# Pairwise bilinear products: plain fp32 matmuls in two row groups of 64, one batch tile at a time, larger output chunks

**Profile.** The page is one execution under the profiler, slowest core; times in us unless marked ns, Lnnn a source line. Parts: engine busy times, 40 slices in busy tenths (PEclk is TensorE's granted clock), DMA queues, the critical chain, the costliest instruction groups (busy, mean ns, idle before and its releaser), DMA issues.

```text
span 770.3 us, 11694 instructions
## 1 busy us (share of the span) xinstructions
PE 658.9 (86%) x3672; PEld 561.5 (73%) x3672; DVE 518.9 (67%) x531; ACT 365.2 (47%) x675; POOL 294.0 (38%) x242
## 2 busy tenths in 40 slices
PE   6887879799897999978996989969999798998885
PEld 5676769687686777867785767857678676876775
DVE  2554569577675777757784777757777686776774
ACT  7999935324462345523462334623356233542343
POOL 4445412234343335334351434423443443532442
PEclk9999989989998999989998999999999999999998
DMA  7988899999999999999998999999999999989999
GB/s 260 332 315 294 307 341 404 361 389 360 362 398 374 385 402 391 369 395 395 398 389 324 369 399 387 400 377 375 399 386 379 405 401 399 379 337 399 380 363 352
DMA packets 85842, 285.66 MB, mean 371 GB/s; under 512 B 5280, under 2 KB 7840, under 8 KB 84000
## 3 DMA queue, kind: packets, MB, share of 16 engines
q1 hardware_dynamic: 81904, 277.89, 93.3%
q10 hardware_dynamic: 3888, 7.08, 2.8%
HBM read 24.90 MB, written 260.05 MB: 370 GB/s over the span
## 4 chain that ended last, share of the span: by engine, by line
DMA 38%; PE 26%; issue 10%; ACT 9%; DVE 8%; POOL 7%; SPq 0%; DVEq 0%; POOLq 0%; ACTq 0%
DMA out_dram<-out_chunk 38%; PE proj L332 19%; DVE out_chunk L515 8%; PE turned L285 8%; ACT w_split L373 5%; POOL out_chunk L471 5%; POOL n_split L462 2%; ACT out_chunk L405 2%; ACT v L364 1%; ACT n_split L389 1%; SPq L263 0%; DMA v<-w_dram 0%; ACT s_split L399 0%; DVEq L509 0%; POOL v L453 0%
## 5 line engine op out<-in xcount | busy, mean ns | idle before, releaser
L515 DVE TENSOR_TENSOR out_chunk<-proj,v 128x896 f32<-128x896 f32 (+6 forms) x531 | 518.9, 1014 | 244.5 <-PE proj L332 124.0
L332 PE MATMUL proj<-w_split,s_split 128*128 128x448 f32 (+5 forms) x2432 | 569.6, 374 | 71.2 <-DVE out_chunk L515 67.0
L332 PEld LDWEIGHTS proj<-w_split,s_split 128*128 128x128 f32 x2432 | 420.5, 193 | 141.1 <-DVE out_chunk L515 59.1
L471 POOL TENSOR_TENSOR out_chunk<-out_chunk,v 128x1024 f32<-128x1024 f32 (+3 forms) x77 | 163.2, 2119 | 335.7 <-DVE out_chunk L515 335.7
L399 ACT CAST s_split<-turned 128x512 fp32r<-128x512 f32 x248 | 145.9, 588 | 265.3 <-PE turned L285 260.2
L285 PE MATMUL turned<-identity,n_split 128*128 128x128 f32 x992 | 153.1, 279 | 22.7 <-ACT w_split L373 9.1
L285 PEld LDWEIGHTS turned<-identity,n_split 128*128 128x128 f32 x992 | 123.0, 143 | 41.3 <-issue 14.5
L405 ACT COPY out_chunk<-proj 128x1024 f32<-128x1024 f32 (+3 forms) x77 | 69.9, 908 | 122.6 <-DMA out_dram<-out_chunk 94.2
L462 POOL TENSOR_TENSOR n_split<-v,n_split 128x256 fp32r<-128x256 f32 x128 | 93.8, 735 | 80.9 <-ACT n_split L389 80.9
L389 ACT CAST n_split<-v 128x256 fp32r<-128x256 f32 x256 | 91.5, 409 | 0.0
L373 ACT CAST w_split<-turned 128x512 fp32r<-128x512 f32 x62 | 65.3, 1174 | 5.7 <-PE turned L285 5.3
## 6 DMA issues: line engine op xcount, KB each, us to landing
out_dram<-out_chunk SPq DMA_DIRECT2D x88, 896.0 KB, 6.3
out_dram<-out_chunk SPq DMA_DIRECT2D x56, 960.0 KB, 6.8
out_dram<-out_chunk SPq DMA_DIRECT2D x48, 1024.0 KB, 5.7
out_dram<-out_chunk SPq DMA_DIRECT2D x48, 768.0 KB, 6.3
out_dram<-out_chunk SPq DMA_DIRECT2D x32, 832.0 KB, 6.3
v<-emb_dram SPq DMA_DIRECT2D x7, 2048.0 KB, 10.1
v<-w_dram ACTq DMA_DIRECT2D x27, 256.0 KB, 3.5
out_dram<-out_chunk SPq DMA_DIRECT2D x8, 704.0 KB, 6.0
```

The costliest lines, as they stand in the source:

```text
L332: last = pe.matmul(proj[:, g % UNITS, t, at:at + n * D], s_split[:, field % S_RING, order * TILES + t, :], w_split[:, cols(pair, n)], star ...
L471: nc.gpsimd.tensor_tensor(chunk, chunk, v[b][:, :, cols(j, n)], ALU.mult).then_inc(relief_ready, 1)
L515: last = nc.vector.tensor_tensor(out_chunk[:, c % OUT_RING, :, to:to + n * D], proj[:, g % UNITS, :, at:at + n * D], v[b][:, :, cols(j, n) ...
```

**Timings so far.**

| | before |
|---|---|
| median of 3 runs | 772.68 us |
| span of the profiled execution | 770.3 us |
| PE, DVE, ACT, POOL busy | 658.9, 518.9, 365.2, 294.0 us |
| moved by DMA | 285.66 MB, mean 371 GB/s |
| chain that ended last: stores | 38% |
| DVE waiting for a store, 150 to 700 us | 100.6 us |
| mean granted TensorE clock | 0.968 of 2.4 GHz |

**Reference program.**

```python
# feature_emb: (2048, 32, 64) fp32    W: (496, 64, 64) fp32    out: (2048, 496, 64) fp32
v_i = feature_emb[:, idx_i, :]
v_j = feature_emb[:, idx_j, :]
proj = jnp.einsum('bpd,ped->bpe', v_i, W)
return proj * v_j
```

**Modification.** The operands are no longer split. The even output columns' weights lie on partitions 0 to 63 and the odd ones' on 64 to 127; the turned fields lie on both halves, shifted by one field between them (a cleared field of padding stands ahead of v). Each step is two fp32 matmuls over 64 rows, one in each row group, that write half the columns each to a PSUM bank of its own. A step has up to 16 pairs, a batch tile 42 steps; eight fields are turned at a time. VectorE joins even and odd columns by writing with a stride of two. Ten steps of a tile (one in four) go to ScalarE and GpSimd. Output chunks are 8 a tile, about 62 pairs each; 20 stages take the first parts of W.

```diff
-TILES = 2
-N_RING = 2
-T_RING = 2
-RELIEF_EVERY = 6
-OUT_PAIRS = 16
-W_STAGES = 4
+HALF = 64
+TURNED = 8
+W_STAGES = 20
+CHUNKS = 8
+RELIEF_EVERY = 4
 OUT_RING = 4
...
-        w_split = sb("w_split", [P, NP * D], F32R)
-        v = [sb(f"v{b}", [P, TILES, F * D]) for b in range(2)]
-        n_split = sb("n_split", [P, N_RING, TILES, 2, 3 * D], F32R)
-        s_split = sb("s_split", [P, S_RING, 2 * TILES, P], F32R)
-        out_chunk = sb("out_chunk", [P, OUT_RING, TILES, OUT_PAIRS * D])
+        w_turned = sb("w_turned", [P, NP * HD])
+        v = [sb(f"v{b}", [P, D + F * D]) for b in range(2)]
+        s_turned = sb("s_turned", [P, S_RING, TURNED, P])
+        out_chunk = sb("out_chunk", [P, OUT_RING, OUT_PAIRS * D])
+        w_stage = sb("w_stage", [P, W_STAGES, W_ROWS * D])
-        proj = ctx.enter_context(nc.psum_tensor("proj", [P, UNITS, TILES, BANK], F32))
-        turned = ctx.enter_context(nc.psum_tensor("turned", [P, T_RING, TURNS, P], F32))
+        proj = ctx.enter_context(nc.psum_tensor("proj", [P, UNITS, 2, BANK], F32))
+        turned = ctx.enter_context(nc.psum_tensor("turned", [P, 2, BANK], F32))
...
+                for k in range(TURNED):
+                    for half in range(2):
+                        batch = slice(half * HALF, (half + 1) * HALF)
+                        last = pe.transpose(turned[:, half, k * HALF:(k + 1) * HALF],
+                                            v[b][batch, cols(g * TURNED + k, 2)], identity[batch, batch])
...
-                for field, _, n in groups[g]:
-                    for t in range(TILES):
-                        for order in range(2):
-                            last = pe.matmul(proj[:, g % UNITS, t, at:at + n * D],
-                                             s_split[:, field % S_RING, order * TILES + t, :],
-                                             w_split[:, cols(pair, n)], start=(order == 0), stop=(order == 1))
+                for i, _, n, at in steps[t]:
+                    pair = first_pair[t] + at
+                    for half in range(2):
+                        rows = slice(half * HALF, (half + 1) * HALF)
+                        window = i + 1 - half
+                        last = pe.matmul(proj[:, t % UNITS, half, at * HD:(at + n) * HD],
+                                         s_turned[rows, window // TURNED, window % TURNED, :],
+                                         w_turned[rows, pair * HD:(pair + n) * HD], start=True, stop=True)
...
+            def keep_group(r, b, g):
+                s = 2 * r + b
+                act.wait_ge(bank_turned, group_event(r, b, g) + 1)
+                if not is_first(r, b):
+                    act.wait_ge(proj_ready, (s - 1) * NS + done_with[g])
+                nc.scalar.copy(s_turned[:, g].rearrange("p k (h x) -> p h k x", h=2),
+                               turned[:].rearrange("p h (k x) -> p h k x", x=HALF)).then_inc(bank_kept, 1)
...
-                        last = nc.vector.tensor_tensor(out_chunk[:, c % OUT_RING, :, to:to + n * D],
-                                                       proj[:, g % UNITS, :, at:at + n * D],
-                                                       v[b][:, :, cols(j, n)], ALU.mult)
+                        last = nc.vector.tensor_tensor(by_parity(out_chunk[:, c % OUT_RING, to:to + n * D]),
+                                                       proj[:, t % UNITS, :, at * HD:(at + n) * HD],
+                                                       by_parity(v[b][:, padded(j, n)]), ALU.mult)
```

More of the change, by code:

```diff
@@ L20 @@
 from contextlib import ExitStack
-from math import ceil
 import concourse.bass as bass
@@ L27, with cut_steps @@
 F32 = mybir.dt.float32
-F32R = mybir.dt.float32r
 P = 128
-TILES = 2
+HALF = 64
 BANK = 512
 UNITS = 3
-N_RING = 2
-T_RING = 2
+TURNED = 8
 S_RING = 4
-AHEAD = 2
-RELIEF_EVERY = 6
+W_ROWS = 8
+W_STAGES = 20
+W_AHEAD = 1
 OUT_RING = 4
-OUT_PAIRS = 16
-W_ROWS = 8
-W_STAGES = 4
[L43 to L59, removed]
-            j += size
[L61 to L78, removed]
+CHUNKS = 8
+RELIEF_EVERY = 4
+V_FIRST = 8
+def cut_steps(fields, most):
+    steps = []
+    for i in range(fields - 7):
+        left, j = fields - 1 - i, i + 1
+        n = -(-left // -(-left // most))
+        while left:
+            size = min(n, left)
+            steps.append([(i, j, size, 0)])
+            j += size
+            left -= size
+    for members in ([fields - 7, fields - 6], [fields - 5, fields - 4, fields - 3, fields - 2]):
+        at, step = 0, []
+        for i in members:
+            step.append((i, i + 1, fields - 1 - i, at))
+            at += fields - 1 - i
+        steps.append(step)
+    return steps
 def bilinear_interaction(nc, emb, w, out):
@@ L83, in bilinear_interaction @@
     NP = w.shape[0]
-    SUPER = B // (TILES * P)
+    TILES = B // P
     NF = F - 1
[L86 to L96, removed]
+    HD = D // 2
@@ L98, in bilinear_interaction @@
+    steps = cut_steps(F, 2 * BANK // D)
+    NS = len(steps)
+    sizes = [sum(n for _, _, n, _ in step) for step in steps]
+    first_pair = [sum(sizes[:t]) for t in range(NS)]
     W_PAIRS = W_ROWS * P // D
     NW = NP // W_PAIRS
[L100 to L137, removed]
-    w_rows = w.rearrange("n e d -> (n e d)").rearrange("(k x m) -> k x m", x=P, m=W_ROWS * D)
+    chunks = [[] for _ in range(CHUNKS)]
@@ new lines, in bilinear_interaction @@
+    for t in range(NS):
+        chunks[min(CHUNKS - 1, (first_pair[t] + sizes[t] // 2) * CHUNKS // NP)].append(t)
+    chunk_of = {t: c for c, ts in enumerate(chunks) for t in ts}
+    chunk_pairs = [sum(sizes[t] for t in ts) for ts in chunks]
+    OUT_PAIRS = max(chunk_pairs)
+    relief = [t for t in range(NS) if t % RELIEF_EVERY == 0 and len(steps[t]) == 1]
+    ND, NR = NS - len(relief), len(relief)
+    NG = F // TURNED
+    needs_group = [(step[-1][0] + 1) // TURNED for step in steps]
+    done_with = [max(t for t in range(NS) if steps[t][0][0] // TURNED == g) + 1 for g in range(NG)]
@@ new lines, in bilinear_interaction @@
+    first_of = {i: min(t for t in range(NS) if steps[t][0][0] == i) for i in range(NF - 7)}
+    turn_after = {first_of[TURNED * g]: g + 1 for g in range(NG - 1)} | {first_of[TURNED * (NG - 1) - TURNED // 2]: NG}
+    for t, g in turn_after.items():
+        needs_group[t] = max(needs_group[t], g - 1)
+    first_order, later_order, n_w = [("v", 0)], [], 0
+    for t in range(NS):
+        want = min(NW, -(-(first_pair[t] + sizes[t]) // W_PAIRS) + W_AHEAD + t // TURNED)
+        first_order += [("w", k) for k in range(n_w, want)]
+        n_w = want
+        for own in (first_order, later_order):
+            own.append(("s", t))
+            if t in turn_after:
+                own.append(("v", turn_after[t]))
@@ new lines, in bilinear_interaction @@
+    first_events = [item for item in first_order if item[0] != "s"]
+    event_of = {item: n for n, item in enumerate(first_events)}
+    assert NP == F * (F - 1) // 2 and 2 * D == P and TILES % 2 == 0 and TILES >= 6 and NP % W_PAIRS == 0
+    assert NS % UNITS == 0 and CHUNKS % OUT_RING == 0 and NG == S_RING and W_STAGES < NW and W_ROWS == 2 * BANK // P
+    assert all(chunks) and all(set(chunks[c]) - set(relief) for c in range(CHUNKS))
+    assert event_of[("v", NG)] == len(first_events) - 1 == NW + NG
@@ L141, in bilinear_interaction, with cols, padded, by_parity @@
+    emb_rows = emb.rearrange("(s p) f d -> s p (f d)", p=P)
+    out_rows = out.rearrange("(s p) n e -> s p (n e)", p=P)
+    w_rows = w.rearrange("n e d -> (n e d)").rearrange("(k x m) -> k x m", x=P, m=W_ROWS * D)
+    def cols(first, n):
+        return slice(first * D, (first + n) * D)
+    def padded(first, n):
+        return cols(first + 1, n)
+    def by_parity(ap):
+        return ap.rearrange("p (x h) -> p h x", h=2)
     with ExitStack() as ctx:
-        def sb(name, shape, dt=F32):
-            return ctx.enter_context(nc.sbuf_tensor(name, shape, dt))
+        def sb(name, shape):
+            return ctx.enter_context(nc.sbuf_tensor(name, shape, F32))
@@ L164, in bilinear_interaction @@
         w_loaded = [sem(f"w_loaded{k}") for k in range(W_STAGES)]
-        w_hi_ready = sem("w_hi_ready")
-        w_lo_ready = sem("w_lo_ready")
-        v_first_loaded = [sem(f"v_first_loaded{k}") for k in range(len(V_FIRST))]
+        v_first_loaded = [sem(f"v_first_loaded{k}") for k in range(2)]
         v_loaded = [sem(f"v_loaded{b}") for b in range(2)]
-        n_hi_ready = sem("n_hi_ready")
-        n_lo_ready = sem("n_lo_ready")
         bank_turned = sem("bank_turned")
@@ L182, in is_first, with before, tile_and_group @@
             return isinstance(r, int) and r == 0 and b == 0
+        def before(r, b):
+            return (r, 0) if b == 1 else (r - 1, 1)
         def following(r, b):
             return (r, 1) if b == 0 else (r + 1, 0)
-        def tile_and_field(r, b, i):
-            return (r, b, i) if i < NF else (*following(r, b), i - NF)
+        def tile_and_group(r, b, g):
```

(193 more changed lines are left out.)

103 lines of the change are left out of this document (27 added, 76 removed).

**Outcome.** The kernel now needs 8.2% less time.

The changed kernel takes 710.11 us (median of 4 runs, 708.01 to 712.10) against 773.0 us for the kernel before on the same chip: a ratio of 0.9185, interval 0.9161 to 0.9209. It is 63 us faster.

A forecast was written before the change was run, and what follows sets the result against it. The prediction took DMA stores as the limit: 285.66 MB at 411 GB/s give 695 us, plus 8 us for the first chunk and the end make 703 us, range 680 to 778, with compute fitting narrowly beneath.

The forecast's parts named there:

- stores are the limit before and after: Whole kernel: storing bounds it before, and after compute has 43 us a batch tile, enough, narrowly.
- the longer store row: Output stores: a row grows from at most 4,096 bytes to about 15,900, raising the DMA rate from 387 GB/s.
- the larger buffers: Output chunks: four buffers of 2 MB in place of 1 MB also bridge dips; no separate size given.
- 285.66 MB at 411 GB/s: All DMA traffic: unchanged bytes at an average of 411 GB/s take 695 us.
- 8 us for the start and the end: First chunk and end: 8 us added; the start fills better, as W needs no splitting and 20 stages load ahead.
- DVE was put at 29 us a tile: Compute side: DVE keeps three quarters of 31,744 elements in 32 instructions, about 29 us a batch tile.
- GpSimd at under 20 us: Compute side: POOL and ACT take ten steps of some 768 elements, under 20 us a batch tile.
- three to five times a column of the kernel before: PE matmuls: plain fp32 allowed three to five 0.237 us slots; with overlap 22 to 37 us a tile, plus 6 for transposes.
- The rival: PE: row groups do not overlap; at four slots a tile takes 65 us, 1,040 us in all; chance of slower 0.19.

**Why the prediction came out right, with two terms off that cancelled.**

The prediction was 703 us (680 to 778), faster; measured were 710.1 us against 773.0.

**What sets the time.** The claim was that stores are the limit before and after, and it holds. With only a quarter of each store left, the changed kernel took 565 us and the kernel before 663 us, against 710 and 773 with all of it. The bytes stayed at 285 MB; the kernel is faster because they move faster: 418 instead of 382 GB/s between 100 and 600 us.

**Where the rate comes from.** The prediction named the longer store row (up to 4,096 bytes before, about 15,900 after) and, beside it, the larger buffers (2 MB each for 1 MB). Both are real and about equal. Counted down from the changed kernel:

| kernel | time | step |
|---|---|---|
| changed: rows of 16 KB, buffers of 8 MB | 710.1 us | |
| stores cut to rows of 4 KB | 729.2 us | 19 us |
| rows of 4 KB, chunks and buffers halved to 4 MB | 745.9 us | 17 us |
| before | 773.0 us | 27 us |

So 36 of the 63 us are the form of the stores: longer rows in larger chunks and deeper buffers. That is the main cause of the outcome, and the two steps of 19 and 17 us show it. The first step changes the length of the rows and the number of transfers together, the second the size of a chunk and the buffers, and no run parts them.

Why the second step costs time is only in part known. Between its two kernels the mean rate from 100 to 600 us falls from 402 to 390 GB/s, the share only from 1.02 to 1.01, and the median stretch of 4 us from 415 to 406 GB/s. So most of the loss is a lower rate of engines that are busy all the time, and its reason stays open. Engines that run short are another effect, at the start of a tile: the read of the next tile is followed by full buffers, an idle PE and a stretch at a granted clock of 0.50 to 0.60. Then the share falls to 0.79 for 4 us in the run with 4 MB of buffers and rows of 8 KB (737 us), and to 0.70 in the kernel before; with rows of 4 KB it stays at 1.02 with 8 MB and falls to no less than 0.84 in any stretch with 4 MB. The Trainium skill, TensorE: Matmul & The Clock Gate, section HAM oscillation — how this bites in real kernels, tells of matmuls that start cold after each wait for DMA; the trace of the kernel before agrees, with 0.60 after 4 us in which PE did nothing. The Trainium skill, DMA: Bandwidth & Descriptors, section Where 436 GB/s comes from, puts the ceiling of the SBUF ports at 435 GB/s; the trace of the changed kernel roughly agrees: of twenty stretches of 8 us from 420 to 580 us eight lie at 428 to 433 GB/s and one at 440. The same section lets HBM bind at about 358 GB/s a core; here, with one core at work, the 500 us in the middle ran at 418, and the measurement decides. By the undisturbed stretches, little is left to gain in them.

**The last 27 us** belong to what no run changed singly: the unsplit operands, the start and the tile order. The traces give part of it. In the first 100 us (rate x 100 us) the changed kernel moves 35.1 MB, and the one with short rows and 4 MB of buffers 34.3, against 29.8 MB before; 4.5 MB at 387 GB/s are about 12 us. The other 15 us match the middle (390 against 382 GB/s). There the DMA engines of the kernel before ran short more often (eleven stretches of 4 us under a share of 0.90, against two). Its rows were somewhat shorter (13.8 pairs on average for 15.5), and a transfer had 256 of them, not 128; which of these counts was not tried and stays open.

**The terms of the sum.** Predicted were 285.66 MB at 411 GB/s, 695 us, and 8 us for the start and the end. The 411 was a choice between two stretches of the kernel before, 397 GB/s with chunks of 12 to 14 pairs and 418 with 14 to 16. At the 6 ns that a row was found to cost (19 us for 49,152 rows on 16 engines), row length makes, by estimate, under 1% between these two, and they differ by 5%. So they did not measure what longer rows bring, and that the choice came so near is in part luck. The middle ran at 418 GB/s: 285.23 / 0.418 = 682 us. The ends cost 24 us, three times the term: in the first 100 us 6.7 MB are missing at that rate (16 us), in the last 26 us, at 295 GB/s, 3.2 MB (8 us). The step that failed is the 8 us for the first chunk and the end. The start does fill better (351 against 298 GB/s in the first 100 us), as W no longer needs splitting, but its transposes and copies still alternate with the first tile's steps, so that PE is busy and the DMA engines are not. This is the window of the kernel after, and then its end:

```profile
40.00:60.00 20.00, 18.83 (x104) 10.16 (x104) 11.54 (x14) 12.86 (x12) 0.00 (x0) 0.91 0.67 282
```

```profile
680.00:705.90 25.90, 8.09 (x76) 5.39 (x72) 8.81 (x14) 2.64 (x3) 4.15 (x3) 0.76 0.69 295
```

PE is busy 18.8 of 20 us while the share is 0.67. The two misses, 13 us too slow in the middle and 16 us too little at the ends, nearly cancel, and that is luck.

**The compute side.** DVE was put at 29 us a tile and took 470.2 / 16 = 29.4; GpSimd at under 20 us and took 282.1 / 15 = 18.8. A plain fp32 column had been allowed three to five times a column of the kernel before (0.237 us for 512), if the two row groups overlap. A step of 480 columns took 0.907 us, 4.1 times as long. The Trainium skill, FP8 and Floating Point Precision, section TensorE Precision Notes, gives true fp32 four passes; the trace agrees with that.

**The rival.** Had the row groups not overlapped, 1,040 us were forecast. They do overlap, and the gain hangs on it: with both matmuls of a step in one row group the kernel took 1,835 us. A step took 3.5 times as long (3.50 against 1.00 us), of which 2.0 is the lost overlap and the rest a PE that ran 1.8 times slower even in transposes that were left alone. The rival had priced the lost overlap and not the slower PE.

**What to carry to other kernels.**

When the DMA share is 1.00, look at the GB/s beside it: between 100 and 600 us the same full share meant 382, 390, 402 and 418 GB/s, by the form of the stores and the depth of the buffers. Halving chunks and buffers cost 17 us here, although the DMA engines hardly ever ran short; so try the depth by a run, and do not judge it from the share. To ask whether compute is the limit, leave out most of the stores and time it, rather than read the chain of waits, which named GpSimd for 35%.

**What the runs showed of the hardware.**

- Two fp32 matmuls over 64 rows in different row groups overlap almost fully: 0.907 us for a pair of 480 columns, and 1.00 us between transposes of W. There, in one row group, a pair took 3.50 us, or about 2.0 us when the slower PE of that run (next point) is taken out.
- In that run every PE instruction was slow from start to end: four untouched transposes of W 1.04 us against 0.59 us. The first transposes of W in the changed kernel, at 8.4 us, are about as slow (eight in 1.94 us), and are fast from 14.7 us on; with one row group they stay slow. The granted clock column reads 1.00 in both, so it does not show this state, and that PE ran at the lower of its two levels, 1.2 and not 2.4 GHz, is only what a factor of 1.8 suggests. The Trainium skill, TensorE: Matmul & The Clock Gate, section What's actually happening, says that the throttled 1.2 GHz is the default and activity releases it. The fast transposes after the first matmuls fit that; why the run with one row group stayed slow, no run shows.
- A store row has a cost of its own, by estimate about 6 ns of one engine's time between rows of 16 and 4 KB (19 us for 49,152 more rows on 16 engines; the cost of 384 more transfers is in it).
- At a full share (medians of 1.00 to 1.02) the rate differs: the median stretch of 4 us ran at 426 GB/s with 8 MB of buffers and rows of 16 KB, at 415 with rows of 4 KB, at 406 with these rows and 4 MB, and at 398 in the kernel before.
- Reading the next tile, 1 MB, goes with a fall of the rate from 426 to 358 GB/s for about 8 us in each tile, at a share of 0.96.
